# Key and value projection tiles in alternating order, a contiguous operand for the width projection, and a reordered handover from queries to attention

## The chip, the cores and the metric

The kernel runs on one core of one Trainium2 chip. The metric is device time in microseconds (us) of one execution; three executions of the kernel before gave 1304.85 to 1305.49 us, median 1305.32 us.

## The reference, cut to what matters

Four stages run one after the other on 1024 tokens (32 batches of 32): a small encoder, two passes of a bidirectional state-space block ("hydra") with a projection back to 512 columns, attention over 16 cached pages and 32 new tokens per batch, and a small routed network. The change lies at the end of the second stage and in the first half of the third.

```python
# end of the hydra stage; h is (S, B, 128), xmid likewise
alpha = sigmoid(gate1)
h = alpha * xmid + (1.0 - alpha) * h
h = xmid + h
h = h @ w_up.T + b_up                      # "width projection", 128 -> 512
x = x + (x_init + transpose(h))

# attention, B 32, S 32, D 128, HQ 32 query heads, HK 8 key heads
q = einsum('bsd,ed->bse', x, Wq).reshape(B, S, HQ, D)
k = einsum('bsd,ed->bse', x, Wk).reshape(B, S, HK, D)
v = einsum('bsd,ed->bse', x, Wv).reshape(B, S, HK, D)
q = rope(rmsnorm(q, q_norm_w)); k = rope(rmsnorm(k, k_norm_w))
k_all = concat([k_cache[block_table], k]); v_all = concat([v_cache[block_table], v])
o = softmax(mask(q @ k_all.T / sqrt(D))) @ v_all
out = o.reshape(B, S, HQ * D) @ Wo.T
```

## The kernel before, in words

One program text holds one instruction list for each engine; the lists are written by hand and meet at semaphores (`wait_ge` on a count, `then_inc` on completion). Every engine works its list in order, so a wait holds back everything behind it on that engine.

**Width projection (L1666).** After the second hydra pass ScalarE copies the pass's result from PSUM to `u` (L810), once for each half of the tokens. VectorE then multiplies `u` by `alpha[:, 2]` (L1278) and adds `xmid` times `alpha[:, 1]` (L1279). `u` is laid out as sequence position by batch, and the projection wants batch by position, so TensorE reads it with a stride of 32 elements. Eight 128x512 fp32 matmuls follow (the profile counts each as two, x16), one for each half and block of 128 output rows. VectorE adds the bias and the input (L1287), ScalarE rounds the sum to fp16 (L818), GpSimd makes the fp16 rest (L598). Ahead of L1278, ScalarE and VectorE split the first block of key weights into two fp16 parts (L744, L1159).

**Key and value projection.** A tile is 128 tokens by 512 output columns: 12 fp16 matmuls (L1676) into one of PSUM banks 0 to 3. 16 key tiles come first, then 16 value tiles. For a key tile ScalarE squares (L823, L825), VectorE rotates into `ab` (L1295, L1298), sums and takes the reciprocal of the norm (L1302, L1306), GpSimd adds the two halves of the rotation (L606), VectorE multiplies by the norm (`normalise_key`, L1310: one 128x512 multiplication with a broadcast operand), TensorE transposes four heads (L1690), ScalarE and VectorE write the two fp16 parts (L835, L1315). TensorE runs the transposes of key n-2 behind the projection of key n. For a value tile ScalarE and VectorE write the two parts (L881, L1335) into one of four `vo16` buffers, and SP stores it (L460). A bank is free for tile n+4 when `s_ab` (keys) or `s_ve` (values) counts tile n.

The weights come in blocks ("slots") of 512 columns, 8 tiles each: two for keys, two for values, eight for queries, in two landing buffers and two fp16 buffers. `split_weights(n, par)` of ScalarE and VectorE fills one.

Beside this the value cache is turned into fp16 parts in 32 chunks: a load by ScalarE's queue (L842, three chunks ahead), ScalarE (L852), GpSimd (`cache_low`, L601), a store (L847). One chunk goes with each key tile, one with every second value tile, and eight with the first sixteen query tiles. SP stores the keys in two halves of 2 MB (L452) when 12 and when 16 key tiles are done, ahead of the stores of the values.

**Queries.** 64 tiles in four turns, as the key tiles but without the multiplication by the norm: the sums of squares stay in `qss`, and `nrq` (L1404, `place_norms`) gives them to the softmax as a scale per row.

**Handover to attention.** After query tile 63: the square root of all of `qss` (L948, 128x256), its reciprocal and scale (L1398, L1399), `place_norms(0)`, the mask, four tiles of masked scores (L1378), the other three `place_norms`, then the inverses (L1385). TensorE starts the first scores (L1757, L1759) when every query tile is stored in fp16 (`s_po`). ScalarE first waits until all queries are in memory and issues the load of the last two head groups of batch 0 (L976), and then runs the four exponentials (L954), the first of which loads its function table.

## Time and profile before

| | |
|---|---|
| median of three runs | 1305.32 us (1304.85 to 1305.49) |
| the profiled execution's own time | 1304.87 us |
| its span, first to last instruction | 1303.1 us |
| mean granted TensorE clock | 0.961 of full |
| busy share of the span: TensorE, VectorE, ScalarE, GpSimd | 91%, 69%, 57%, 51% |
| chain that ended last: TensorE, VectorE, issue | 79%, 7%, 4% |

The span is 1.8 us shorter than the execution's own time. Busy shares are means over stages with different limits, so the rows further down are read stage by stage. A row of the table of stretches gives for each engine the busy time and in brackets the count of instructions, then the granted TensorE clock (1.00 is full) and what the DMA engines did.

### The profile page before, as it was taken

The page shows a single profiled execution, that of the slowest core. Times are in us where ns is not written, and L with a number is a line of the kernel's source. Part 1 is how long each engine was busy: PE and PEld are TensorE (multiplying, and loading weights), DVE is VectorE, ACT ScalarE, POOL GpSimd, SP SyncE. Part 2 cuts the span into 40 slices and gives each one's busy share as a digit, 9 for nine tenths or more (in the row PEclk, how much of TensorE's full clock was granted, in tenths as well). Part 3 has the DMA queues.
Part 4 walks back from the last instruction along what each step waited for, and adds up shares of the span by engine and source line. Part 5 has one row for each costly group of instructions (what it writes and reads, how often), then busy time and mean ns, then how long its engine had stood idle before and what let it go on. Part 6 is the DMA issues. An engine that isn't in the chain of part 4 may idle for free.

```text
span 1303.1 us, 32853 instructions
## 1 busy us (share of the span) xinstructions
PE 1188.1 (91%) x9497; PEld 772.8 (59%) x9497; DVE 895.1 (69%) x1925; ACT 740.6 (57%) x1691; POOL 664.7 (51%) x1104
## 2 busy tenths in 40 slices
PE   0779897779999999889999999999999998999994
PEld 0544644334455555378888888888888884444442
DVE  4836584785587888778888888888888875332335
ACT  1225553554566775477777777777777774231223
POOL 3711002663367885577777777777777750000020
PEclk9968998989999999889999999999999999999996
DMA  6300000439757763577777777777777788844001
GB/s 140 122 0 1 1 0 33 151 115 300 258 176 224 211 217 94 150 193 211 213 210 210 209 209 210 210 209 209 210 210 211 210 227 246 245 128 132 1 1 66
DMA packets 152926, 207.55 MB, mean 159 GB/s; under 512 B 16545, under 2 KB 106913, under 8 KB 152610
## 3 DMA queue, kind: packets, MB, share of 16 engines
q1 hardware_dynamic: 133746, 180.86, 49.8%
q10 hardware_dynamic: 19120, 25.96, 6.1%
q8 instruction: 29, 0.48, 0.2%
q14 instruction: 31, 0.25, 0.1%
HBM read 154.33 MB, written 52.43 MB: 159 GB/s over the span
## 4 chain that ended last, share of the span: by engine, by line
PE 79%; DVE 7%; issue 4%; ACT 3%; POOL 2%; ACTq 2%; DMA 1%; POOLq 0%; SPq 0%; DVEq 0%
PE psum L1757 13%; PE psum L1786 13%; PE psum L1836 13%; PE psum L1676 12%; PE psum L1771 9%; PE psum L1789 2%; PE psum L1534 2%; PE psum L1690 2%; PE psum L1769 2%; DMA vn_s<-vo 1%; PE psum L1579 1%; PE psum L1666 1%; PE psum L1759 1%; PE psum L1553 1%; DVE condT L1152 1%
## 5 line engine op out<-in xcount | busy, mean ns | idle before, releaser
L1676 PE MATMUL psum<-w,x 128*128 128x512 f16 x1152 | 265.5, 383 | 2.1 <-DVE vo L1335 2.1
L1378 DVE CUSTOM_DVE_ANT_0 prob<-psum,mask,nrow 128x544 f32<-128x544 f32 x256 | 199.5, 779 | 88.1 <-PE psum L1759 85.8
L653 POOL TENSOR_SCALAR prob<-prob,ri 128x544 f32<-128x544 f32 x256 | 184.3, 720 | 109.1 <-DVE ri L1385 99.9
L1757 PE MATMUL psum<-kring,q 128*128 128x512 f16 x768 | 224.5, 383 | 3.5 <-DVE mx L1378 2.0
L962 ACT ACTIVATE phi<-psum 128x512 f16<-128x512 f32 (+1 forms) x256 | 165.9, 649 | 106.5 <-PE psum L1771 106.5
L1786 PE MATMUL psum<-phi,vring 128*128 128x128 f16 x2048 | 206.7, 219 | 1.7 <-DVE plo L1391 1.7
L1391 DVE TENSOR_TENSOR plo<-psum,phi 128x512 f16<-128x512 f32 (+1 forms) x256 | 193.8, 758 | 14.6 <-ACT phi L962 6.4
L954 ACT ACTIVATE prob<-prob,mx 128x544 f32<-128x544 f32 x256 | 191.6, 749 | 6.8
L618 POOL COPY kring<-KT 128x256 f32 x512 | 188.3, 399 | 14.1 <-issue 6.6
L1676 PEld LDWEIGHTS psum<-w,x 128*128 128x128 f16 x1152 | 113.6, 99 | 125.1 <-issue 5.8
L1786 PE MATMUL psum<-plo,vring 128*128 128x128 f16 x1024 | 184.7, 219 | 0.0
L1836 PE MATMUL psum<-wo,o 128*128 128x512 f16 x768 | 166.9, 379 | 2.7 <-DVE o L1443 2.7
L1786 PEld LDWEIGHTS psum<-phi,vring 128*128 128x128 f16 x2048 | 168.1, 98 | 1.9 <-ACT phi L962 1.9
L1771 PE MATMUL psum<-pkb,prob 128*128 128x128 f32 x1024 | 158.8, 278 | 4.0 <-POOL prob L653 4.0
L1759 PE MATMUL psum<-kring,q 128*128 128x32 f16 x768 | 137.6, 179 | 0.0
L1836 PEld LDWEIGHTS psum<-wo,o 128*128 128x128 f16 x768 | 75.1, 98 | 91.9 <-issue 2.9
L1771 PEld LDWEIGHTS psum<-pkb,prob 128*128 128x128 f32 x1024 | 114.4, 142 | 19.5 <-POOL prob L653 4.5
L1757 PEld LDWEIGHTS psum<-kring,q 128*128 128x128 f16 x768 | 75.5, 98 | 68.2 <-issue 6.3
L623 POOL TENSOR_TENSOR ab<-ab 128x512 f32<-128x512 f32 x64 | 81.2, 1269 | 55.0 <-DVE ab L1298 53.9
L698 POOL TENSOR_TENSOR x2T<-x2T,hT 128x4096 f32<-128x4096 f32 x1 | 9.3, 9323 | 181.2 <-DVE hT L1455 181.2
L1786 PEld LDWEIGHTS psum<-plo,vring 128*128 128x128 f16 x1024 | 100.2, 98 | 1.4
L1295 DVE TENSOR_TENSOR ab<-psum,tabs 128x512 f32<-128x512 f32 x80 | 55.0, 687 | 44.2 <-ACT stage L825 35.5
(279 smaller groups left out, 1957.2 us busy)
## 6 DMA issues: line engine op xcount, KB each, us to landing
vring<-vc_s SPq DMA_DIRECT2D x512, 128.0 KB, 3.0
q_s<-stage SPq DMA_DIRECT2D x16, 1024.0 KB, 5.6
o_s<-oring SPq DMA_DIRECT2D x32, 512.0 KB, 2.6
q<-q_s SPq DMA_DIRECT2D x31, 512.0 KB, 3.2
oland<-o_s SPq DMA_DIRECT2D x8, 1792.0 KB, 12.1
KT<-in_vc ACTq DMA_DIRECT2D x32, 256.0 KB, 2.9
vc_s<-KT ACTq DMA_DIRECT2D x32, 256.0 KB, 3.3
wland<-in_wqT SPq DMA_DIRECT2D x8, 1024.0 KB, 10.0
```

The source lines that it names most:

```text
L618: pool.tensor_copy(kring[:, par, n, :], KT[:, ds(page * (HK * S), HK * S)]).then_inc(s_kc, 1)
L653: pool.tensor_scalar(prob[:, slot, :], prob[:, slot, :], ri[:, slot:slot + 1], PSCALE, ALU.mult, ALU.mult).then_inc(s_pn, 1)
L954: act.activation(prob[:, slot, :], prob[:, slot, :], ACT.Exp, bias=mx[:, slot:slot + 1], scale=-1.0, accum_out=rs[:, slot:slot + 1]).then_ ...
L962: act.activation(phi[:, half, LC * u:LC * u + LC + P * u], turned(u), ACT.Copy).then_inc(s_ph, 1)
L1378: dve.tensor_tensor_reduce(out=prob[:, slot, :], in0=score(k), in1=mask[:, k // 8 % 2, :], scale=nrow[:, k // 8 % 2, group(k):group(k) + 1 ...
L1391: dve.tensor_tensor(plo[:, half, at], turned(u), phi[:, half, at], ALU.subtract).then_inc(s_pl, 1)
L1676: mm = pe.matmul(out, lhsT=lhsT, rhs=rhs, start=(k == 0 and a + b == 0), stop=(k == KC - 1 and a == 1))
L1757: pe.matmul(s[:, 0:LC].rearrange("p (a c) -> p a c", c=S), lhsT=q, rhs=kring16[:, par, 0:NPP, l, S * g:S * g + S], start=m == 0, stop=m == 2)
L1759: mm = pe.matmul(s[:, LC:LK], lhsT=q, rhs=kring16[:, par, NPP, l, S * g:S * g + S], start=m == 0, stop=m == 2)
L1771: mm = pe.transpose(bank(4 + u)[:, P * c:P * c + P], prob[:, slot, P * c:P * c + P], G("ident"))
L1786: pe.matmul(o, lhsT=vring[:, par, c, l, D * g:D * g + D], rhs=part[:, half, at], start=(c == 0 and l == 0 and part is phi), stop=False)
L1836: mm = pe.matmul(bank(m), lhsT=o16[:, par, a, r, P * m:P * m + P], rhs=wo16[:, par, b, r, :], start=first and par + r + n == 0, stop=last ...
```

## The change

1. **Order of tiles.** A table `KV_ORDER` sets the order of the 32 key and value tiles: k0 k1, then v0 k2 v1 k3 to v5 k7, then v6 v7 k8 k9, then v8 k10 to v13 k15, then v14 v15. TensorE, ScalarE, VectorE and GpSimd follow it. Banks 0 to 3 go by the place in this order. The slots come in the order key, value, key, value. Slots 2 and 3 are split behind v6 and v7, slot 4 (queries) behind k15, slot 5 at the end. `vo16` moves from `vo` to `KT`.
2. **Key norm.** `normalise_key` is four TENSOR_SCALAR of 128x128 in place of one TENSOR_TENSOR of 128x512.
3. **Stores.** SP stores the first half of the keys behind v13 and the second half behind v15; in between there are only value stores.
4. **Width projection.** ScalarE multiplies by 1 - alpha while it copies `u`; VectorE adds `xmid` half by half and writes the result batch by position into `ub`; TensorE reads it without a stride. The first split of weights comes behind this on VectorE.
5. **Handover.** The norms of the first 56 query tiles are made during tiles 57 and 58, those of the last 8 at the end. `place_norms` of batch 0 is split likewise, that of batch 1 comes behind the inverses, those of 2 and 3 in attention's pairs 1 and 2. A small exponential loads the table ahead. The four exponentials come ahead of the load of the last two head groups. TensorE waits for `s_po` behind the first four tiles of scores.

```diff
-WSLOTS = [("wkT", n) for n in range(2)] + [("wvT", n) for n in range(2)] + [("wqT", n) for n in range(HK)]
+WSLOTS = [(name, n) for n in range(2) for name in ("wkT", "wvT")] + [("wqT", n) for n in range(HK)]
+KV_ORDER = [("k", 0), ("k", 1)] + [t for n in range(6) for t in (("v", n), ("k", n + 2))] + \
+    [("v", 6), ("v", 7), ("k", 8), ("k", 9)] + [t for n in range(8, 14) for t in (("v", n), ("k", n + 2))] + [("v", 14), ("v", 15)]
...
+                if n in (8, 10):
+                    load_weights(4 + (n - 8) // 2)
+                if n == 13:
+                    store_keys(0)
+            store_keys(1)
...
-                    act.activation(u[:, HALF * h:HALF * h + HALF], bank(2 + h), ACT.Copy).then_inc(s_u, 1)
+                    act.activation(u[:, HALF * h:HALF * h + HALF], bank(2 + h), ACT.Copy, scale=alpha[:, ds(i + 2, 1)]).then_inc(s_u, 1)
...
+                    if n == 0:
+                        split_weights(1, 1)
+                    elif n == 15:
+                        split_weights(4, 0)
+                else:
+                    value_high(n)
+                    if n == 14:
+                        key_rms(KTILES - 1)
+                    elif n == 6:
+                        split_weights(2, 0)
+                    elif n == 7:
+                        split_weights(3, 1)
...
+            query_norms(LASTQ, QTURNS * QTILES)
+            act.activation(rs[:, 7:8], eps_qk[:, :], ACT.Exp)
...
+            for n in range(4):
+                exponentials(n, n)
             act.wait_ge(s_qst[0], 16 * (HK + 1))
             act.wait_ge(s_qst[1], 16 * (HK + 1))
             act.wait_ge(s_in[0], 32)
             act.dma_start(q16[:, 0, EARLY:].rearrange("p g l n -> p g (l n)"), q16_s[0, :, EARLY:]).then_inc(s_in[0], 16)
-            for n in range(4):
-                exponentials(n, n)
...
+            for h in range(2):
+                sl = slice(HALF * h, HALF * h + HALF)
+                dve.wait_ge(s_u, 5 + h)
+                dve.scalar_tensor_tensor(out=ub.rearrange("p (b s) -> p s b", s=S)[:, 16 * h:16 * h + 16, :],
+                                         in0=xmid[:, sl].rearrange("p (s b) -> p s b", b=B), scalar=alpha[:, 1:2],
+                                         in1=u[:, sl].rearrange("p (s b) -> p s b", b=B), op0=ALU.mult, op1=ALU.add).then_inc(s_ub, 1)
             split_weights(0, 0)
...
-                x = heads(ab[:, n % 4, 0, :])
-                dve.tensor_tensor(x, x, bc(kms[:, n, :], 2, [P, REP, D]), ALU.mult).then_inc(s_kn, 1)
+                for r in range(REP):
+                    x = ab[:, n % 4, 0, D * r:D * r + D]
+                    dve.tensor_scalar(x, x, kms[:, n, r:r + 1], None, ALU.mult).then_inc(s_kn, 1)
...
-                          rhs=u[:, :].rearrange("p (s b) -> p b s", b=B)[:, 16 * h:16 * h + 16, :],
+                          rhs=ub[:, HALF * h:HALF * h + HALF],
...
+            for at, (kind, n) in enumerate(KV_ORDER):
+                slot = 2 * (n // WTILES) + (kind == "v")
                 if n % WTILES == 0:
-                    next_weights(n // WTILES)
+                    next_weights(slot)
...
+                if at >= 4:
+                    bank_read(at - 4)
+                projected(slot % 2, n, at)
+                if kind == "k" and n >= 2:
+                    turn_heads(n - 2, n - 2, s_kn, REP)
+                elif kind == "v" and n >= 14:
+                    turn_heads(n, n, s_kn, REP)
```

VectorE from the last `utok` of hydra to the norm of the first keys, before (`w` is the split of a weight block, `x2T` the bias and input behind the width projection, `ab` and `kms` belong to a key tile):

```order
L1159 SCALAR_TENSOR_TENSOR w<-wland,w 128x2048
L1278 TENSOR_SCALAR u<-u,alpha 128x1024
L1279 SCALAR_TENSOR_TENSOR u<-xmid,alpha,u 128x1024
L1287 SCALAR_TENSOR_TENSOR x2T<-psum,pka,x2T 128x512 x8
L1295 TENSOR_TENSOR ab<-psum,tabs 128x512
L1298 TENSOR_TENSOR ab<-psum,tabs 128x4x64 x2
L1302 TENSOR_REDUCE kms<-vo 128x2
L1295 TENSOR_TENSOR ab<-psum,tabs 128x512
L1298 TENSOR_TENSOR ab<-psum,tabs 128x4x64 x2
L1302 TENSOR_REDUCE kms<-vo 128x2
L1159 SCALAR_TENSOR_TENSOR w<-wland,w 128x2048
L1306 RECIPROCAL kms<-kms 128x4
```

The same place in the changed kernel, up to the first value tile (its line numbers are those of the changed kernel; `cacc` is `ub`, and `KT` at L1355 is the value buffer):

```order
L1311 SCALAR_TENSOR_TENSOR cacc<-xmid,alpha,u 128x16x32 x2
L1192 SCALAR_TENSOR_TENSOR w<-wland,w 128x2048
L1321 SCALAR_TENSOR_TENSOR x2T<-psum,pka,x2T 128x512 x8
L1329 TENSOR_TENSOR ab<-psum,tabs 128x512
L1332 TENSOR_TENSOR ab<-psum,tabs 128x4x64 x2
L1336 TENSOR_REDUCE kms<-vo 128x2
L1192 SCALAR_TENSOR_TENSOR w<-wland,w 128x2048
...
L1340 RECIPROCAL kms<-kms 128x4
L1345 TENSOR_SCALAR ab<-ab,kms 128x128 x4
L1355 SCALAR_TENSOR_TENSOR KT<-psum,KT 128x512
```

The operand of the width projection is made ahead of the first split; the second split moves from behind the second key tile to behind the first, and value tiles stand between key tiles.

VectorE at the handover, before, from the last fp16 rests of the queries to the inverses:

```order
L1344 TENSOR_TENSOR stage<-psum,stage 128x4x128 x3
L1396 MEMSET mask 128x32 x2
L1398 RECIPROCAL qss<-qss 128x256
L1399 TENSOR_SCALAR qss<-qss 128x256
L1404 COPY nrq<-qss 32x8x8 x4
L1366 COPY nrow<-nrq 128x8
L1368 TENSOR_SCALAR mask<-pkb,intf 128x512
L1378 ISA prob,mx<-psum,mask,nrow 128x544
...
L1404 COPY nrq<-qss 32x8x8 x12
L1385 RECIPROCAL ri<-rs 128x1 x3
```

VectorE at the same place in the changed kernel:

```order
L1392 COPY nrq<-qss 32x7x8 x4
L1401 TENSOR_TENSOR stage<-psum,stage 128x4x128 x2
L1458 MEMSET mask 128x32 x2
L1386 RECIPROCAL qss<-qss 128x32
L1387 TENSOR_SCALAR qss<-qss 128x32
L1392 COPY nrq<-qss 32x8 x4
L1428 COPY nrow<-nrq 128x8
L1430 TENSOR_SCALAR mask<-pkb,intf 128x512
...
L1447 RECIPROCAL ri<-rs 128x1 x3
L1392 COPY nrq<-qss 32x8x8 x4
```

ScalarE at the handover in the changed kernel:

```order
L924 ACTIVATE stage<-psum 128x4x128 x3
L929 ACTIVATE qss<-qss,eps_qk 128x32
L978 ACT_TABLE_LOAD
L978 ACTIVATE rs<-eps_qk 128x1
L984 ACTIVATE prob,rs<-prob,mx 128x544 x4
L1008 DMA q<-q_s 128x512
```

The reciprocal at the end shrinks from 256 to 32 columns, twelve copies move from ahead of the inverses to behind them, the table load moves ahead, and the load of the last two head groups moves behind four exponentials.

## Rows read from the trace of the kernel before

**Rows 1.** Stretches: us, busy (count) of PE, PEld, DVE, ACT, POOL; PEclk; DMA share, GB/s
```profile
228.30:299.10 70.80, 55.60 (x253) 26.51 (x252) 60.07 (x106) 37.25 (x128) 47.08 (x32) 0.93 0.43 142
299.10:343.80 44.70, 42.10 (x198) 19.03 (x195) 20.41 (x28) 18.85 (x31) 14.28 (x10) 1.00 0.94 311
...
537.90:563.90 26.00, 15.91 (x79) 8.37 (x78) 18.25 (x55) 11.04 (x26) 13.84 (x29) 0.61 0.83 206
```
**Rows 2.** The chain that ended last: start us, us, what (pieces from 137 to 377 us)
```profile
137.45 3.45 PE psum L1631 x8
...
214.36 14.12 PE psum L1666 x16
...
242.18 3.85 PE psum L1676 x12
...
373.46 2.59 PE psum L1676 x12
376.49 2.59 PE psum L1676 x12
```
**Rows 3.** Timeline, width projection and first keys: start us, us, engine, line, operation, [idle before <-releaser]
```profile
206.92 0.66 PE L1660 MATMUL psum<-pkb,utok 128*128 128x128 f32 x4 [0.35 <-DVE utok L1272]
208.10 1.90 ACT L744 ACTIVATE w<-wland 128x2048 f16<-128x2048 f32 x1
210.03 2.29 DVE L1159 SCALAR_TENSOR_TENSOR w<-wland,w 128x2048 f16<-128x2048 f32 x1 [3.17 <-ACT w L744]
213.02 1.28 DVE L1279 SCALAR_TENSOR_TENSOR u<-xmid,alpha,u 128x1024 f32<-128x1024 f32 x1
...
216.48 0.75 DVE L1287 SCALAR_TENSOR_TENSOR x2T<-psum,pka,x2T 128x512 f32<-128x512 f32 x1 [2.17 <-PE psum L1666]
...
217.97 1.16 POOL L598 TENSOR_TENSOR x<-x2T,x 128x512 f16<-128x512 f32 x1 [108.75 <-ACT x L818]
...
232.12 0.69 DVE L1295 TENSOR_TENSOR ab<-psum,tabs 128x512 f32<-128x512 f32 x1 [2.84 <-ACT vo L825]
...
241.09 1.09 PE L1690 MATMUL psum<-pkb,ab 128*128 128x128 f32 x4 [4.84 <-DVE ab L1310]
```
**Rows 4.** Groups of instructions, key tiles, 239 to 300 us: busy us, mean ns, idle before
```profile
L1310 DVE TENSOR_TENSOR ab<-ab,kms 128x512 f32<-128x512 f32 x14 | 20.2, 1446 | 0.5
...
L601 POOL TENSOR_TENSOR KT<-KT 128x512 f16<-128x512 f32 x14 | 25.2, 1800 | 0.5 <-ACT KT L852 0.5
...
L1690 PE MATMUL psum<-pkb,ab 128*128 128x128 f32 x56 | 10.0, 305 | 15.2 <-DVE ab L1310 15.2
```
**Rows 5.** The same view, value tiles, 300 to 356 us
```profile
L1335 DVE SCALAR_TENSOR_TENSOR vo<-psum,vo 128x512 f16<-128x512 f32 x16 | 10.8, 688 | 19.7 <-ACT vo L881 19.7
...
L881 ACT ACTIVATE vo<-psum 128x512 f16<-128x512 f32 x16 | 9.5, 597 | 20.3 <-DMA vn_s<-vo 18.7 <-PE psum L1676 1.2 <-issue 0.3
```
**Rows 6.** Short stretches: us, PE busy (count), PEclk, DMA share, GB/s
```profile
210.00:211.00 1.00, 0.00 (x0) 0.72 0.00 0
...
220.00:224.00 4.00, 4.00 (x5) 1.00 0.16 60
```
**Rows 7.** Timeline of the handover
```profile
544.46 1.74 DVE L1398 RECIPROCAL qss<-qss 128x256 f32<-128x256 f32 x1
...
548.42 0.79 DVE L1378 CUSTOM_DVE_ANT_0 prob<-psum,mask,nrow 128x544 f32<-128x544 f32 x1 [0.23 <-DVE mask L1368]
...
550.04 0.38 ACTq L976 DMA_DIRECT2D q<-q_s  x1
...
558.43 0.63 PE L1757 MATMUL psum<-kring,q 128*128 128x512 f16 x1
```
**Rows 8.** DMA issues, 536 to 560 us: KB each, median us to landing
```profile
q<-q_s ACTq DMA_DIRECT2D x1, 128.0 KB, 4.3
vnew<-vn_s SPq DMA_DIRECT2D x4, 32.0 KB, 4.4
```
**Rows 9.** Timeline: SP's last issues for the values of batch 0
```profile
556.18 0.78 SPq L506 DMA_DIRECT2D vnew<-vn_s  x2
```

More of the change, by code:

```diff
@@ L447, in _, with store_keys @@
             kv = k16_s.rearrange("b p n -> p b n")
-            for h in range(2):
+            def store_keys(h):
                 sp.wait_ge(s_po, 12 + 4 * h)
@@ L914, in act_queries @@
                     slot = 4 + 2 * i + n // WTILES
-                    if n % WTILES == 1 and not (isinstance(i, int) and slot == len(WSLOTS) - 1):
+                    if n % WTILES == 1 and 5 < slot + 1 < len(WSLOTS):
                         split_weights(slot + 1, n // WTILES + 1)
@@ L1412, in _ @@
                 masked_scores(n, 0, n)
[L1413 to L1414 removed]
             for n in range(3):
                 inverse(n, n)
+            place_norms(1, 0, HK)
             def dve_turn(i):
                 for j in range(8):
+                    if isinstance(i, int) and i == 0 and j in (1, 2):
+                        place_norms(j + 1, 0, HK)
                     if j % 4 == 0 and not (isinstance(i, int) and 2 * i + j // 4 + 1 >= B):
```

219 lines of the change are left out of this document (113 added, 106 removed).

## The prediction

> **What bounds the kernel now.** I read the table of stretches first, then the chain that ended last, then timelines of the three places that the change touches. Attention and everything behind it keep their instructions, so three stretches matter. In the key stretch TensorE is busy 55.6 of 70.8 us at a mean clock of 0.93, while VectorE is busy 60.1; in the value stretch TensorE is busy 42.1 of 44.7 us and VectorE only 20.4 [rows 1]. So keys wait for VectorE: TensorE stood 15.2 us ahead of the transposes, for the multiplication by the norm, which takes 1.45 us [rows 4]. Values are bound by TensorE, and VectorE idles. The reader should see in the chain what TensorE alone needs: 2.59 us for the 12 matmuls of a tile, and 3.03 us from one query tile to the next, with the transposes (376.49 less 373.46) [rows 2]. The same 12 took 3.85 us at 242 us [rows 2], behind a gap of 4.84 us [rows 3]. The granted clock falls in such gaps: TensorE's last work of the hydra stage ended at 207.6 [rows 3], and between 210 and 211 us the mean is 0.72 with TensorE empty [rows 6], so the clock passes from 1.00 (2.4 GHz) to 0.50 (1.2 GHz) there, some 2.9 us behind the last work. The third place is the handover, 26.0 us with TensorE busy 15.9 at a clock of 0.61 [rows 1].
>
> **Term 1, the width projection.** Now it starts at 214.36 and takes 14.12 us for 16 passes, 0.88 each [rows 2]. Eight passes of the same shape without a stride took 3.45 us, 0.43 each (L1631) [rows 2]. The clock isn't the reason, since it was 1.00 in the middle of them [rows 6] and 5 passes in 4 us are 0.8 each still; I put the factor of two down to the stride. In the changed kernel ScalarE's second copy of `u` ends near 208.2 (it is followed by L744 at 208.10 [rows 3], the two overlapping slightly). VectorE makes `ub` in two halves. Their price isn't shown, since they write with a stride of 32 elements: half of L1279's 1.28 us [rows 3] is 0.64, twice that 1.28. The first half of the tokens is done early; the second ends at 208.9 to 209.5. TensorE starts at 209.2 and ends at 209.2 + 16 x 0.43 = 216.1. Its clock holds, because it stood only 1.6 us.
>
> VectorE is the next to be late: its split (L1159) waits for ScalarE's (208.1 + 1.9 = 210.0) and takes 2.29 us [rows 3], to 212.4, and only then come the eight sums L1287. The first is done at 213.15. From a sum's start to its fp16 rest's start on GpSimd are 217.97 - 216.48 = 1.49 us, and the rest takes 1.16 [rows 3]. So the first rest runs 213.9 to 215.0, and GpSimd needs 1.2 for each further one. Key tile 0 needs four of them: 215.0 + 3 x 1.2 = 218.6. It started at 228.3, right behind the projection (214.36 + 14.12 = 228.5). **Term 1: 9.7 us earlier.** Whether `ub` costs 0.64 or 1.28 doesn't matter, because the split covers it; if that cover were gone, 0.6. The Trainium skill's page "SBUF — State Buffer" has a note on SBUF's 16-byte lines: a strided access that enters a new line with each element pays. By it VectorE's strided writes would sit at the dear end, 1.28, and the sum would not change.
>
> **Term 2, keys and values.** Before: 228.3 to 343.8, 115.5 us [rows 1]. TensorE alone needs 16 x 3.03 for keys and 16 x 2.59 for values, 89.9 us. Does anything else bind a pair (one key, one value, 5.62 us)? VectorE was busy 60.1 us for 16 keys and two splits, which is at most 3.75 a key, and a value adds 0.69 [rows 5]: 4.4, under 5.62 even if the four 128x128 multiplications cost no less than the one of 1.45. GpSimd, 47.1 us over 16 keys and chunks [rows 1], has 2.94 for a key and half a chunk more (0.9): 3.8. ScalarE, 37.3 us [rows 1], has 2.33 a key, a value 0.60 [rows 5], half a chunk 0.3, splits about 0.5: 3.8. So TensorE binds, and the price of the four small multiplications falls out. Between 0 and 0.36 each (a quarter of 1.45) both ends are hidden.
>
> The order still leaves four waits, worked out from the splits (ScalarE 1.90, then VectorE 2.29 [rows 3], not together):
> - v0 needs slot 1, which is split behind the squares of k0. k0 ends at 221.2; from a tile's end to VectorE's start are 1.2 us for the squares (228.3 + 2.6 to 232.12 [rows 3]); splits 1.9 and 2.3: 226.6, with the steps from engine to engine 226.7. k1 ends at 223.8. **2.9 us.**
> - k8 needs slot 2, split behind v6: 0.6 + 1.9 + 2.3 behind its end and some 0.4 from engine to engine, and only v7 (2.6) covers it. **2.6**, and 0.8 more where k8 and k9 stand together and the transposes of k7 wait for VectorE.
> - Slot 4 is split behind k15. VectorE comes to the last value rest about 9.3 us behind k15's end, where TensorE has 6.5 us of work. **2.9** ahead of the first query tile.
>
> That is 9.2 us. Three of these gaps, and that of 2.5 us between the width projection and k0, last about as long as TensorE had stood when its clock fell (2.9 [rows 3, 6]), so each may or may not end in a fall. A fall costs 3.85 - 2.59 = 1.3 us [rows 2]; I take two, 2.6, and keep none and four for the range. New length 89.9 + 9.2 + 2.6 = 101.7. **Term 2: 13.8 us less.**
>
> The waits for the stores of the values (18.7 us of ScalarE's time, L881 [rows 5]) go: the four buffers now last four pairs, 22 us, not four values, 10, and the 2 MB of keys no longer stand ahead of them. What is late next is the stores of the keys; the first is issued some 13 us ahead of its first reader, and I cost it at nothing. The same page of the Trainium skill says that VectorE in a mode that uses both port pairs and GpSimd lock each other out for a whole instruction. The row on it here is L601, which took 1.80 us in the mean against 1.16 for the like L598 [rows 4, 3]. By that rule each key's four multiplications could wait up to 1.2 us for `cache_low`, which the pairs hide (transposes have 2 us to spare), and only k7 and k15 would show: the sum would be 2 us smaller.
>
> **Term 3, queries and handover.** The 64 query tiles run at 3.03 us each, bound by TensorE; the early norms put some 1.8 us on VectorE in tile 58 (1.74 x 224 / 256, and the scale), hidden by three tiles of banks, at most 1 us if not. At the end VectorE's reciprocal falls from 1.74 us [rows 7] to about 0.3, and the copies behind it by an estimated 0.6, so the first masked scores start at 546.4 in place of 548.42; four exponentials then end by 552, and the inverses no longer wait for twelve copies. By that alone the first transposes would come 5 us earlier. But two loads hold it. The last two head groups were asked for at 550.04 [rows 7]; now this comes behind the fourth exponential's issue, at 551.3 to 552.0, and lands 4.3 us later [rows 8]: 555.6 to 556.3. The sixth tile of scores (L1757 at 558.43 [rows 7]) can't start before, a gain of 2.1 to 2.8. And SP's list is unchanged: the last values of batch 0 are issued by 557.0 [rows 9] and land 4.4 later [rows 8], at 561.4; TensorE first used them at 563.9, where the stretch in rows 1 ends: a gain of at most 2.5. **Term 3: 2.5 us less**; bounds 0 (new copies in pairs 1 and 2 eat it) and 5.
>
> **Sum.** 9.7 + 13.8 + 2.5 = 26.0 us off the profiled execution's own 1304.9, which is 0.4 under the median of 1305.3: **1279 us.**
>
> **The rivals.**
> - *Smoother.* ScalarE and VectorE split earlier than I laid it out, or the clock holds in the gaps. Without the falls and with half of the 9.2 us: 1279 - 2.6 - 4.6 = 1272; with all of it gone 1267. For it: the splits' order is by hand. Against it: each wait above is bound to an end of a tile. Chance 0.15.
> - *The stride isn't the reason.* If a pass stays at 0.88 us, the projection ends at 209.2 + 14.1 = 223.3 and term 1 shrinks to 5.0: 1284. For it: the operands differ in tile too. Chance 0.08.
> - *A bound in the pairs.* A pair at 6.2 us and not 5.62, by ports or by ScalarE, which also issues the cache's DMAs, over 14 pairs: 8 us less gain, 1287; with the lock's 2, 1289. For it: GpSimd's L601 already stretches. Chance 0.15.
> - *Slower: the cache stream.* The stage also carries 24 chunks. At a DMA share of 0.94 the value stretch did 8 in 44.7 us, 5.6 each [rows 1]; if the store of values, chunks and key stores together hold that pace, the stage takes 24 x 5.6 = 134 us, 32 more than 101.7: 1311. It decides from 5.3 us a chunk on. Against it: the key stretch did one in about 4.4 us at a share of 0.43 [rows 1], and the stage's 22 MB (12 of chunks, 4 of values, 4 of weights, 2 of keys) in 102 us are 216 GB/s, where 311 was reached [rows 1]. Chance 0.04.
>
> **How the numbers follow.** The forecast has 0.58, its own range 1273 to 1284. The range reaches to the low end of *smoother* (1267) and to the high end of the pair bound (1289), with the bounds of term 3 inside; outside are the slow case and part of both tails, about 0.15. A measurement of this kernel tells some 0.2% (2.6 us) from no change. Faster: 0.95; the same: 0.01; slower: 0.04.
>
> **What would show it.** Passes of the width projection near 0.43 us and k0 near 218.6; the first query tile near 320; gaps ahead of v0, k8 and the first query tile of 2 to 3 us each, and no wait of ScalarE for `vn_s`; handover 2.5 us shorter, with TensorE's sixth scores waiting for the load of `q`. A first query tile past 330 would say that pairs are bound by something else; passes at 0.88, that the stride was innocent; a handover 5 us shorter, that the loads don't hold it.

## The result, and the profile after

| | before | after |
|---|---|---|
| median us (lowest to highest, 4 executions each) | 1305.4 (1304.85 to 1305.81) | 1292.5 (1291.83 to 1294.95) |
| ratio, 95% interval | | 0.9905 (0.9888 to 0.9922) |
| the profiled execution's own time; span | 1304.9; 1303.1 | 1292.95; 1291.2 |

The change is faster, by 12.9 us, half of the 26.0 forecast, and 3.5 us above the end of the range. The traces, cut at the same places, say where it went. Places are the last TensorE work of hydra, k0's first matmul, the first query tile, the last query tile's projection, the first weighted sum of values, and the end of attention's last one.

| stretch | before us | after us | change | forecast |
|---|---|---|---|---|
| start to the end of hydra | 207.6 | 208.4 | +0.8 | 0 |
| hydra to k0 (term 1) | 20.7 | 11.0 | -9.7 | -9.7 |
| keys and values (term 2) | 115.5 | 112.3 | -3.2 | -13.8 |
| query tiles | 194.3 | 194.2 | -0.1 | 0 |
| handover (term 3) | 25.9 | 24.6 | -1.3 | -2.5 |
| attention | 515.0 | 515.3 | +0.3 | 0 |
| behind attention | 224.2 | 225.5 | +1.3 | 0 |
| span | 1303.1 | 1291.2 | -11.9 | -26.0 |

Of the 14.1 us that are missing, 10.6 are in keys and values, 1.2 in the handover, and 2.3 in stretches for which no change was forecast.

The stretches of the kernel after, keys and values and then the handover, show what limits them (columns as in [rows 1]; the second starts, as its like there does, with the transposes behind the last query tile's projection, just ahead of the table's place).

```profile
219.40:331.70 112.30, 96.34 (x448) 45.40 (x449) 100.25 (x180) 55.32 (x158) 53.52 (x44) 0.95 0.61 199
525.70:550.50 24.80, 16.01 (x80) 8.57 (x79) 17.39 (x54) 10.96 (x26) 13.59 (x28) 0.66 0.82 204
```

VectorE is busy 100.25 of the 112.3 us of keys and values. Before, the key stretch and the value stretch had 60.07 and 20.41, 80.5 together [rows 1]. TensorE has 96.34 busy. The groups of the stretch from 232 to 334 us name the work that grew (busy us, mean ns, idle before).

```profile
L1345 DVE TENSOR_SCALAR ab<-ab,kms 128x128 f32<-128x128 f32 x61 | 40.6, 723 | 0.5
L612 POOL TENSOR_TENSOR KT<-KT 128x512 f16<-128x512 f32 x22 | 25.2, 1155 | 3.9 <-ACT KT L866 3.9
L1743 PE MATMUL psum<-pkb,ab 128*128 128x128 f32 x64 | 10.2, 282 | 8.5 <-DVE ab L1345 8.5
```

One of the four small multiplications by the key norm takes 723 ns in the mean, so four take 2.9 us where one 128x512 took 1.45 [rows 4]. GpSimd's `cache_low` in turn fell from 1800 ns [rows 4] to 1155. The timeline of two keys shows how (rows of VectorE, GpSimd and TensorE; those of ScalarE are left out).

```profile
243.15 1.27 POOL L619 TENSOR_TENSOR ab<-ab 128x512 f32<-128x512 f32 x1 [3.24 <-DVE ab L1332]
...
243.52 3.41 DVE L1345 TENSOR_SCALAR ab<-ab,kms 128x128 f32<-128x128 f32 x4
244.38 2.27 POOL L612 TENSOR_TENSOR KT<-KT 128x512 f16<-128x512 f32 x2
246.84 0.68 DVE L1350 TENSOR_TENSOR stage<-psum,stage 128x512 f16<-128x512 f32 x1
...
246.98 0.66 PE L1743 MATMUL psum<-pkb,ab 128*128 128x128 f32 x4 [0.61 <-DVE ab L1345]
...
249.46 1.27 POOL L619 TENSOR_TENSOR ab<-ab 128x512 f32<-128x512 f32 x1 [2.82 <-DVE ab L1332]
249.63 0.16 DVE L1340 RECIPROCAL kms<-kms 128x4 f32<-128x4 f32 x1
249.83 2.48 DVE L1345 TENSOR_SCALAR ab<-ab,kms 128x128 f32<-128x128 f32 x4
250.69 1.16 POOL L612 TENSOR_TENSOR KT<-KT 128x512 f16<-128x512 f32 x1
```

The ends of the instructions tell it. The four begin at 243.52 beside GpSimd's addition for the next key (L619), which ends at 244.42. Then two rests of cache chunks stand at GpSimd, until 246.65, and the four are done at 246.93, a quarter of a microsecond behind. At 249.83 only one rest follows the addition, and the four take 2.48, so a GpSimd instruction more is worth 0.93. A key with one chunk and a key with two take turns (one chunk goes with each key, one with every second value). The first of the four alone takes 0.98 us, that is until the addition has ended.

```profile
243.52 0.98 DVE L1345 TENSOR_SCALAR ab<-ab,kms 128x128 f32<-128x128 f32 x1
```

With this VectorE has hardly any idle time left in a pair (from 285.0 to 320.5 us it is busy 34.74 of 35.5), and pairs take 5.6 and 6.4 us in turn (from one key's transposes to the next: 5.62, 6.39, 5.67, 6.39, 5.67), 5.95 in the mean of these. TensorE's gaps in keys and values, from the timeline, are these.

```profile
228.11 7.03 PE L1729 MATMUL psum<-w,x 128*128 128x512 f16 x24 [3.37 <-DVE w L1192]
...
274.34 5.28 PE L1729 MATMUL psum<-w,x 128*128 128x512 f16 x12 [3.84 <-issue]
284.92 0.66 PE L1743 MATMUL psum<-pkb,ab 128*128 128x128 f32 x4 [2.18 <-DVE ab L1345]
...
325.95 0.66 PE L1743 MATMUL psum<-pkb,ab 128*128 128x128 f32 x4 [2.27 <-DVE ab L1345]
330.80 0.66 PE L1743 MATMUL psum<-pkb,ab 128*128 128x128 f32 x4 [1.60 <-DVE ab L1345]
331.70 7.93 PE L1729 MATMUL psum<-w,x 128*128 128x512 f16 x36 [0.25 <-issue]
```

The gaps ahead of v0 and k8 are the forecast ones, k8's longer (3.84 against 2.6). The 12 matmuls behind it take 5.28 us and not 2.59. ScalarE no longer waits for `vn_s` in this stretch, as forecast.

The width projection went as laid out but for the clock: `ub` takes 2.04 us in two halves (1.0 each), and 16 passes 8.83 us with their first part at the lower clock.

```profile
208.34 2.04 DVE L1311 SCALAR_TENSOR_TENSOR cacc<-xmid,alpha,u 128x512 f32<-128x512 f32 x2 [0.65 <-ACT u L824]
...
210.43 8.83 PE L1719 MATMUL psum<-cacc,pka 128*128 128x512 f32 x16 [2.04 <-DVE cacc L1311]
...
219.40 0.81 PE L1729 MATMUL psum<-w,x 128*128 128x512 f16 x3
```

At the handover the sixth tile of scores waits for the load of `q`, as forecast, and comes 18.5 us behind the transposes that follow the last query tile's projection (544.21 less 525.7), where it came after 20.5 (558.43 [rows 7] less 537.9).

```profile
539.60 0.33 ACTq L1008 DMA_DIRECT2D q<-q_s  x1
...
544.21 0.61 PE L1806 MATMUL psum<-kring,q 128*128 128x512 f16 x1 [2.92 <-DMA q<-q_s]
```

### The profile page after: what moved, and what is told of

It is laid out like the page before. It is cut to its first block, busy times and chain, and to the rows that moved or that the text cites. A ratio compares the mean times of both kernels' runs of the same rounds, so it can differ in the third digit from the quotient of the medians.

```text
span 1291.2 us, 32917 instructions
## 1 busy us (share of the span) xinstructions
PE 1182.8 (92%) x9497; PEld 773.4 (60%) x9497; DVE 918.1 (71%) x1980; ACT 740.8 (57%) x1693; POOL 653.8 (51%) x1104
## 4 chain that ended last, share of the span: by engine, by line
PE 84%; DVE 6%; issue 3%; ACT 3%; ACTq 1%; POOL 1%; DMA 1%; POOLq 0%; DVEq 0%
PE psum L1729 15%; PE psum L1806 13%; PE psum L1835 13%; PE psum L1886 13%; PE psum L1820 9%; PE psum L1743 2%; PE psum L1838 2%; PE psum L1587 2%; PE psum L1632 2%; PE psum L1818 2%; DVE ab L1345 1%; PE psum L1626 1%; PE psum L1808 1%; PE psum L1606 1%; DVE condT L1185 1%
```

## The experiments

Theory L: a multiplication of VectorE on tiles in SBUF and an SBUF instruction of GpSimd exclude each other for a whole instruction; each of the four is a new start at which it can lose, so the price hangs on the number of instructions and on what GpSimd has waiting. Theory S: small instructions are dear by themselves. Theory R: the alternating order binds at 6 us a pair whatever the norm costs. All runs are compared with the kernel before on the same chip; where two of them are compared with each other, it is by stretches of the trace, since the end of hydra, up to which they are the same, lay between 206.9 and 212.5 us.

**One multiplication again** (`e1_tt`), on the changed kernel:

```diff
-                for r in range(REP):
-                    x = ab[:, n % 4, 0, D * r:D * r + D]
-                    dve.tensor_scalar(x, x, kms[:, n, r:r + 1], None, ALU.mult).then_inc(s_kn, 1)
+                x = heads(ab[:, n % 4, 0, :])
+                dve.tensor_tensor(x, x, bc(kms[:, n, :], 2, [P, REP, D]), ALU.mult).then_inc(s_kn, REP)
```

> The changed kernel with the key norm as one 128x512 TENSOR_TENSOR again (1.45 us a key before), everything else kept. Theory L (the four small TENSOR_SCALARs cost 2.5 to 3.4 us a key, because each waits for a whole GpSimd instruction, and that makes VectorE the bound of a key-value pair at 6.0 us): a pair falls to 5.62, keys and values from 112.3 us to about 104, the time to 1283 to 1286. Theory S (they are dear by themselves, four instructions with their own start-up): the same here. Theory R (the alternating order itself binds, by banks or by ScalarE): a pair stays at 6.0 and the time at 1292.

Measured: 1284.1 us (1282.88 to 1287.65), ratio to before 0.9827 (0.979 to 0.9863). Every pair takes 5.62 us, and k0 to the first query tile 102.4 us (220.68 to 323.06), where the forecast had 101.7. Its gaps:

```profile
229.39 5.34 PE L1728 MATMUL psum<-w,x 128*128 128x512 f16 x24 [3.37 <-DVE w L1192]
270.70 4.26 PE L1728 MATMUL psum<-w,x 128*128 128x512 f16 x12 [2.27 <-issue]
279.22 0.66 PE L1742 MATMUL psum<-pkb,ab 128*128 128x128 f32 x4 [1.06 <-DVE ab L1344]
317.42 0.66 PE L1742 MATMUL psum<-pkb,ab 128*128 128x128 f32 x4 [1.25 <-DVE ab L1344]
322.14 0.66 PE L1742 MATMUL psum<-pkb,ab 128*128 128x128 f32 x4 [1.48 <-DVE ab L1344]
323.06 7.93 PE L1728 MATMUL psum<-w,x 128*128 128x512 f16 x36 [0.25 <-issue]
```

3.37 + 2.27 + 1.06 + 1.25 + 1.48 + 0.25 = 9.7 us, against 9.2 forecast. R falls. And the one multiplication shows the lock too, in its own timeline:

```profile
242.75 1.27 POOL L619 TENSOR_TENSOR ab<-ab 128x512 f32<-128x512 f32 x1 [2.79 <-DVE ab L1332]
242.91 0.17 DVE L1340 RECIPROCAL kms<-kms 128x4 f32<-128x4 f32 x1
243.17 1.39 DVE L1344 TENSOR_TENSOR ab<-ab,kms 128x512 f32<-128x512 f32 x1
243.97 2.72 POOL L612 TENSOR_TENSOR KT<-KT 128x512 f16<-128x512 f32 x2
```

It begins at 243.17, the addition ends at 244.02, and it is done at 244.56: some 0.85 us of waiting and 0.54 of work. GpSimd's two rests then take 2.72 and not 2.27, since the first of them waited for it.

**Four small ones in the kernel before** (`e2_before_ts`), everything else as it was:

```diff
-                x = heads(ab[:, n % 4, 0, :])
-                dve.tensor_tensor(x, x, bc(kms[:, n, :], 2, [P, REP, D]), ALU.mult).then_inc(s_kn, 1)
+                for r in range(REP):
+                    x = ab[:, n % 4, 0, D * r:D * r + D]
+                    dve.tensor_scalar(x, x, kms[:, n, r:r + 1], None, ALU.mult).then_inc(s_kn, 1)
```

> The kernel before with only the key norm changed to four 128x128 TENSOR_SCALARs. L and S: VectorE already binds the key tiles at 3.76 us each, so each key grows by 1.0 to 2.0 us and the time by 16 to 30, to 1321 to 1335. R: within 3 us of 1305, since the price of the norm would not matter.

Measured: 1320.3 us (1318.32 to 1323.09), ratio 1.0099 (1.0062 to 1.0136). A key now takes 5.1 us in the mean (4.8 and 5.4 in turn) against 3.76. The four take 2.48 in place of 1.45; the rest of the growth is the clock's, since every second key's 12 matmuls stand behind a gap of 2.2 us and take 4.3, and VectorE waits 0.57 for their result. From k0 to the last query tile the trace has 327.2 us against 309.8. The rows of the group, 235 to 300 us:

```profile
L1311 DVE TENSOR_SCALAR ab<-ab,kms 128x128 f32<-128x128 f32 x48 | 27.9, 640 | 0.4
...
L601 POOL TENSOR_TENSOR KT<-KT 128x512 f16<-128x512 f32 x13 | 18.7, 1440 | 0.3 <-ACT KT L852 0.3
```

So this part of the change, alone, makes the kernel slower, by 14.5 us, a little under the 16 that I had as the least. It costs 17.4 us of trace here and 9.9 in the alternating order (below), which hides about half of it.

**The norm on ScalarE** (`e3_act_norm`), on the changed kernel: the same four multiplications, by another engine.

```diff
+            def key_normalise(n):
+                act.wait_ge(s_kr2, n + 1)
+                act.wait_ge(s_add, n + 1)
+                for r in range(REP):
+                    x = ab[:, n % 4, 0, D * r:D * r + D]
+                    act.activation(x, x, ACT.Copy, scale=kms[:, n, r:r + 1]).then_inc(s_kn, 1)
...
-                for r in range(REP):
-                    x = ab[:, n % 4, 0, D * r:D * r + D]
-                    dve.tensor_scalar(x, x, kms[:, n, r:r + 1], None, ALU.mult).then_inc(s_kn, 1)
```

> The changed kernel with the four multiplications of a key on ScalarE (four 128x128 ACTIVATEs with a scale per row, about 0.2 us each) in place of VectorE. L and S: VectorE falls to about 3.6 us a pair, TensorE binds at 5.62, keys and values take 98 to 104 us, the time 1278 to 1284, below the run with the one TENSOR_TENSOR by 0 to 4 us. R: 1292 or more, as ScalarE gets another 1 us a pair.

Measured: 1289.7 us (1286.88 to 1292.75), ratio 0.987 (0.9832 to 0.9907). One takes 390 ns in the mean on ScalarE beside a GpSimd that has 1259 for its rests, and pairs are back at 5.62 us. Keys and values take 106.3 us (219.74 to 326.04): the gap ahead of k8 is 3.13 with 12 matmuls in 4.18 behind it, and waits of 2.17 and 1.49 for ScalarE stand at the end. Stage and time are above what I expected (98 to 104, 1278 to 1284): the pairs came as L and S say, the waits at the turns and the lower clock behind two gaps were not in it (24 matmuls behind the gap ahead of v0 take 7.03 us, in `e1_tt` 5.34). On ScalarE the four don't wait for GpSimd: they take 1.28 us beside its addition, and 1.28 at 323.20, where GpSimd stands still. That says nothing yet about small instructions on VectorE; the next run does.

**A short rest on GpSimd** (`e4b_short_rest`), on the changed kernel, four small ones kept. The kernel leaves out the low part of the cached values; ScalarE fills it with a copy, an instruction more for each chunk:

```diff
-                pool.tensor_tensor(vcut[c % OUT16][:, 1, :], vland[c % LAND], vcut[c % OUT16][:, 0, :],
+                pool.tensor_tensor(vcut[c % OUT16][:, 1, 0:16], vland[c % LAND][:, 0:16], vcut[c % OUT16][:, 0, 0:16],
...
+                act.activation(vcut[c % OUT16][:, 1, :], vland[c % LAND], ACT.Copy)
```

> The changed kernel with its four 128x128 multiplications kept, but GpSimd makes the fp16 rest of a chunk of the value cache for only 16 of its columns, and ScalarE fills the rest part with a plain copy of the loaded chunk; so the low parts of the cached values are not those of the reference. In the changed kernel the four take 2.5 to 3.4 us a key (0.72 us each in the mean), and k0 to the first query tile take 112.3 us. Theory L (each small TENSOR_SCALAR of VectorE that meets a GpSimd instruction waits until that one has ended): with most of GpSimd's 1.16 us instruction gone the four take 0.9 to 1.3 us a key, except where they still meet the addition of the two rotation halves; pairs of key and value take 5.6 us, and the stage is 4 to 9 us shorter. Theory S (small instructions are dear by themselves): the four stay at 2.4 us or more a key and pairs at 6.0.

Measured, one execution: 1287.1 us. Every pair takes 5.62 us, the four take 1.57 us in the pairs, and keys and values 102.5 us.

```profile
246.93 1.27 POOL L619 TENSOR_TENSOR ab<-ab 128x512 f32<-128x512 f32 x1 [4.18 <-DVE ab L1333]
247.09 0.17 DVE L1341 RECIPROCAL kms<-kms 128x4 f32<-128x4 f32 x1
247.29 1.57 DVE L1346 TENSOR_SCALAR ab<-ab,kms 128x128 f32<-128x128 f32 x4
248.15 0.22 POOL L612 TENSOR_TENSOR KT<-KT 128x16 f16<-128x16 f32 x1
```

The same instructions on VectorE, and GpSimd's alone made shorter, took 0.9 to 1.8 us off a key. The 1.57 us left are above the 0.9 to 1.3 I had written, because all of them meet the addition first (until 248.20). S falls as the main cause. A part of it is true: where GpSimd stands still, the four take 0.88 us (at 329.87 in the changed kernel), and the one large has 0.54 of work (`e1_tt`).

**Four and two TENSOR_TENSORs** (`e10_four_tt`, `e12_two_tt`), on the changed kernel. Is it the kind of instruction, or the number of its starts?

```diff
-                    dve.tensor_scalar(x, x, kms[:, n, r:r + 1], None, ALU.mult).then_inc(s_kn, 1)
+                    dve.tensor_tensor(x, x, kms[:, n, r:r + 1].to_broadcast([P, D]), ALU.mult).then_inc(s_kn, 1)
```

```diff
+                for r in range(0, REP, 2):
+                    x = heads(ab[:, n % 4, 0, :])[:, r:r + 2, :]
+                    dve.tensor_tensor(x, x, bc(kms[:, n, r:r + 2], 2, [P, 2, D]), ALU.mult).then_inc(s_kn, 2)
```

> The changed kernel with each of the four TENSOR_SCALARs of 128x128 written as a TENSOR_TENSOR of 128x128 with a broadcast operand; the count of instructions and the elements stay. If the lock belongs to the kind of instruction (TENSOR_SCALAR on one fp32 operand waits for GpSimd's whole instruction, TENSOR_TENSOR shares the port and both stretch): the four take 1.4 to 1.9 us a key, GpSimd's rest of a chunk grows from 1.16 us to about 1.5, pairs take 5.6 us, and the time is within 3 us of the 1284 of the kernel with one TENSOR_TENSOR. If the count of instructions is what costs (theory S, or a lock met anew at every start of an instruction of any kind): 2.4 us or more a key, pairs at 6.0, and the time stays at 1292.

> The changed kernel with the key norm as two TENSOR_TENSORs of 128x256. One of 128x512 took 1.39 us in a pair, four of 128x128 2.62 or 3.57 us. Theory L (a start of VectorE on tiles in SBUF waits for the GpSimd instruction that runs, and a waiting GpSimd instruction goes in between two of VectorE's): the first waits 0.8 us for the addition of the rotation halves, the second 1.2 us for one rest of a chunk, so the two take 2.3 to 2.6 us for each key, whether one chunk stands at GpSimd or two; VectorE then needs about 5.6 us a pair, pairs take 5.6 to 5.7 us and the time is 1284 to 1287. If each further instruction only adds a fixed cost (2.95 less 1.39 over three: 0.5 us), the two take 1.9 us.

Measured, one execution each: 1292.4 and 1291.3 us. Four take 3.57 or 2.62 us a key, a little more than the TENSOR_SCALARs, in the first kernel; two take 2.42 for each key shown, whether one chunk follows or two, in the second.

```profile
243.35 3.57 DVE L1345 TENSOR_TENSOR ab<-ab,kms 128x128 f32<-128x128 f32 x4
244.20 2.37 POOL L612 TENSOR_TENSOR KT<-KT 128x512 f16<-128x512 f32 x2
```

```profile
243.52 2.42 DVE L1345 TENSOR_TENSOR ab<-ab,kms 128x256 f32<-128x256 f32 x2
244.32 2.64 POOL L612 TENSOR_TENSOR KT<-KT 128x512 f16<-128x512 f32 x2
```

So the kind of operation, which I had suspected, doesn't matter. The first start waits for the end of the addition, 0.85 us. At a boundary behind it a GpSimd rest that stands ready goes in between, for 0.93 us (3.41 less 2.48), and with two instructions there is one such boundary, with four there are enough for both rests. With 0.88 us of work for four (what they took beside an idle GpSimd, at 329.87 in the changed kernel) that gives 0.85 + 0.88 + 0.93 = 2.66 and, with two chunks, 3.59, against 2.62 and 3.57 measured; for two, whose work lies between 0.54 and 0.88, 2.3 to 2.7, against 2.42. The sum is good to some 0.2 us: for four TENSOR_SCALARs it gives the same 2.66 and 3.59, where 2.48 and 3.41 were measured, and without a rest 1.73, where `e4b_short_rest` had 1.57. The time of `e12_two_tt` missed its expectation (1284 to 1287): its pairs take 5.62 to 5.83 us, as expected, but the keys' chain still ends later at the turn, so that the gap ahead of k8 is 3.84 and the transposes two tiles on wait 2.26, with matmuls at the lower clock behind both; keys and values take 109.3 us. What more starts cost is thus largely outside the steady pairs. Of the 6.9 us against `e1_tt`, 1.7 are not theirs: they are the lower clock behind the gap ahead of v0, which stands before the first multiplication by the norm.

**The stride put back** (`e5_strided`), on the changed kernel, `ub` in `u`'s order:

```diff
-                dve.scalar_tensor_tensor(out=ub.rearrange("p (b s) -> p s b", s=S)[:, 16 * h:16 * h + 16, :],
+                dve.scalar_tensor_tensor(out=ub[:, sl].rearrange("p (s b) -> p s b", b=B),
...
-                          rhs=ub[:, HALF * h:HALF * h + HALF],
+                          rhs=ub.rearrange("p (s b) -> p b s", b=B)[:, 16 * h:16 * h + 16, :],
```

> The changed kernel with ub written in u's own order, so that TensorE again reads the operand of the width projection with a stride of 32 elements; all else stays, the early place of the projection too. Stride theory: a pass takes 0.86 to 0.88 us at the full clock, in place of 0.43, the 16 passes take 13.8 to 14.1 us in place of 8.8, key tile 0 starts 4.5 to 5 us later relative to the end of the hydra stage (16 in place of 11.0), and the time is about 1297. Rival (the pass was slow because of the operand's tile or the place, not the stride): passes stay at 0.43 and nothing changes.

Measured: 1298.6 us (1296.24 to 1301.12), ratio 0.9932 (0.9907 to 0.9957). The 16 passes take 14.02 us, 0.88 each, and k0 comes 15.5 us behind hydra, in place of 11.0.

```profile
209.38 0.75 DVE L1311 SCALAR_TENSOR_TENSOR cacc<-xmid,alpha,u 128x512 f32<-128x512 f32 x1 [0.17 <-ACT u L824]
...
210.18 14.02 PE L1719 MATMUL psum<-cacc,pka 128*128 128x512 f32 x16 [1.66 <-DVE cacc L1311]
```

The stride it is; 4.5 us of term 1 are the stride's, the other 5.2 the earlier place. The strided passes don't depend on the clock: from 211.7 to 215.1 us, at a granted clock of 0.51, and from 215.2 to 218.6, at 1.00, TensorE begins a pass every 0.86 us. Those without a stride do: the 16 take 8.83 us in the changed kernel, in part at 0.50, and 7.13 in `e1_tt`, at 1.00 throughout. Without it a half of `ub` takes 0.75 on VectorE, with it 1.0: the strided side costs VectorE 0.3 a half where it cost TensorE half a microsecond a pass.

**The load one exponential earlier** (`e6_load_earlier`), on `e1_tt`:

```diff
-            for n in range(4):
+            for n in range(3):
                 exponentials(n, n)
...
             act.dma_start(q16[:, 0, EARLY:].rearrange("p g l n -> p g (l n)"), q16_s[0, :, EARLY:]).then_inc(s_in[0], 16)
+            exponentials(3, 3)
```

> The kernel with one multiplication by the key norm (1284.1 us), with the load of the last two head groups of batch 0 issued between the third and the fourth exponential in place of behind the fourth. Load theory (the sixth tile of scores waits for this load, and all behind it follows): the load lands about 1.2 us earlier, the sixth tile of scores starts 1.2 us earlier behind the last query tile, and so does the first weighted sum: time 1283. Rival (the values of batch 0 and the low clock set the end of the handover): the sixth scores start earlier, but the first weighted sum and the end do not move by more than 0.3 us.

Measured: 1284.9 us (1281.64 to 1286.62), ratio 0.9814 (0.9791 to 0.9838), by time not to be told from `e1_tt`. From the last query tile to the first weighted sum the trace has 22.8 us against 25.3 in `e1_tt` and 24.6 in the changed kernel. The sixth scores come 17.1 us behind the transposes that follow the last query tile's projection, against 19.1 in `e1_tt` and 18.5 in the changed kernel. Not all of that is the edit's: the load is issued 12.5 us behind them in place of 13.3 and 13.9, 0.8 to 1.4 earlier, near the 1.2 expected, and in `e1_tt` it took 5.8 us from issue to use where the two others took 4.7 and 4.6. What waits next is the second bound that the prediction named, the values of batch 0:

```profile
536.93 0.61 PE L1806 MATMUL psum<-kring,q 128*128 128x512 f16 x1 [1.65 <-DMA q<-q_s]
542.78 0.23 PE L1835 MATMUL psum<-phi,vring 128*128 128x128 f16 x1 [0.38 <-DMA vnew<-vn_s]
```

In the profiled execution (1286.1 us) hydra ended 2.5 us later than in that of `e1_tt` (1285.2), which hides the gain between these two; the other executions have no trace.

**Splits of weights earlier** (`e7_early_splits`, slot 1 and slot 2; `e8_slot1_early`, slot 1 alone), on `e6_load_earlier`. The same lines are moved on ScalarE and on VectorE: that of slot 1 from behind the first key tile to behind the loop over the width projection's sums, that of slot 2 from behind v6 to behind the squares of k7.

```diff
+            split_weights(1, 1)
...
-                    if n == 0:
-                        split_weights(1, 1)
+                    if n == 7:
+                        split_weights(2, 0)
...
-                    elif n == 6:
-                        split_weights(2, 0)
```

> One multiplication by the key norm, the load between the third and the fourth exponential, and two splits of weights earlier: slot 1 behind the sums of the width projection in place of behind the first key tile, slot 2 ahead of the norm of key 6 in place of behind value tile 6. If the gaps ahead of v0 and k8 are what the places of the splits make them (3.4 us with a clock fall of 1.7 behind it, and 2.3 us): both gaps are under 0.5 us, keys and values take 95 to 97 us in place of 102.4, and the time is about 1276 (1272 to 1279). Rival (what the split displaces on VectorE comes late in its place: the rotation of k0, the norm of k6): new waits ahead of the first transposes and a stage of 99 us or more, 1280.

> The kernel with both early splits, with the split of slot 2 put back behind value tile 6; only slot 1 is split early, behind the sums of the width projection. If the lost part of the kernel with both was the split of slot 2 alone (it pushed the norm of k6, and with the split of slot 3 behind it the rotation of k8, so that TensorE stood 4.2 us), the gap ahead of v0 stays closed, the gap ahead of k8 is 2.3 us again, keys and values take 97.5 to 99 us in place of 102.4, and the time is 1279 to 1282. Rival (closing a gap early only moves the wait to k8, whose split ends when it did): the stage stays at 102 us and the time at 1284.

Measured: 1286.9 us (1280.91 to 1288.87), ratio 0.9835 (0.9807 to 0.9862), with both splits early. The gaps ahead of v0 and k8 are gone (0 and 0.30), and k8 starts 45.4 us behind k0 where it took 51.7. But VectorE's next split, of slot 3, now stands between the last value rest and the rotation of k8, and waits for ScalarE:

```profile
273.35 2.29 DVE L1192 SCALAR_TENSOR_TENSOR w<-wland,w 128x2048 f16<-128x2048 f32 x1 [1.11 <-ACT w L757]
...
275.56 0.68 DVE L1330 TENSOR_TENSOR ab<-psum,tabs 128x512 f32<-128x512 f32 x1
...
278.86 1.11 PE L1741 MATMUL psum<-pkb,ab 128*128 128x128 f32 x4 [4.21 <-DVE ab L1345]
279.32 0.68 DVE L1330 TENSOR_TENSOR ab<-psum,tabs 128x512 f32<-128x512 f32 x1
...
279.76 4.47 PE L1727 MATMUL psum<-w,x 128*128 128x512 f16 x10
```

All of the gain is given back: keys and values take 102.3 us, as without the edit (102.6 in `e6_load_earlier`), and not the 95 to 97 expected; what came is the rival. With slot 1 alone it is 1281.8 us (1278.85 to 1285.43), ratio 0.9819 (0.9795 to 0.9843), with 99.7 us for keys and values, 0.7 above what I expected, since a gap of 1.27 ahead of v0 stays. It beats both kernels, and its trace has the shortest stage and span (1277.1, of the fastest of its six executions); its interval overlaps those of `e1_tt` and `e6_load_earlier`.

## Why the prediction was right or wrong

**Faster, but outside the range: the failed step is in term 2.** It said that with TensorE binding a pair at 5.62 us "the price of the four small multiplications falls out. Between 0 and 0.36 each (a quarter of 1.45) both ends are hidden". The upper end was the cost of one large instruction divided by four. But of L1310's 1.45 us some 0.9 was not work: it was one wait for the GpSimd instruction beside it, which ends at 253.43, 0.89 us behind L1310's start, in the kernel before.

```profile
252.17 1.26 POOL L606 TENSOR_TENSOR ab<-ab 128x512 f32<-128x512 f32 x1 [0.92 <-DVE ab L1298]
...
252.54 1.45 DVE L1310 TENSOR_TENSOR ab<-ab,kms 128x512 f32<-128x512 f32 x1
```

A wait isn't divided with the elements; it can come anew at each start. The four cost 0.72 each, 2.9 a key, twice the bound of 1.45, and VectorE then has no time left in a pair of 5.9 us, where I had it busy for at most 4.4. With one multiplication the same order takes 102.4 us where I had 101.7, and the time 1284.1 where I had 1279.

**The rule was at hand and was given the wrong multiplicity.** What the runs show here: VectorE's SBUF multiplications end with the GpSimd instruction they meet, and one start, two starts and four starts take 1.39, 2.42 and 3.57 us. The Trainium skill's page "SBUF — State Buffer" (section "SBUF: two separate sides") says the same: the shared ports are an exclusive lock held for a whole instruction, for a VectorE operation in a two-port mode, and also for one with two SBUF inputs against a GpSimd operation that reads SBUF. The second case agrees with the traces, where the TENSOR_TENSORs wait until the addition has ended (`e1_tt`, `e10_four_tt`, `e12_two_tt`); which mode the TENSOR_SCALARs ran in no run shows, but they wait in the same way (243.52 to 244.50). In the prediction I let the lock come once a key, for at most 1.2 us, against `cache_low` alone; it came up to three times, and against the addition of the rotation too. I read L601's mean of 1.80 as GpSimd being the one that loses, while the same lock was already in VectorE's row.

**The rival "a bound in the pairs"** is the case that came in, by ports as it said, at 5.9 us a pair and not 6.2. It gave 1287 to 1289 and the time was 1292.5. It priced the pairs alone, and at too much: 14 pairs at 0.6 are 8 us, where 11 spacings lost 3.5; what it left out, the turns, the handover and the stretches outside, came to more. Against `e1_tt` the changed kernel loses 9.9 us in keys and values. The steady pairs (11 spacings of one key's transposes to the next, 65.3 us against 61.9) are 3.5 of it. The rest is at the turns: the matmuls behind the gap ahead of v0 take 7.03 in place of 5.34 (1.7), the gap ahead of k8 grew from 2.27 to 3.84 (1.6) and the 12 matmuls behind it from 4.26 to 5.28 (1.0), the transposes two tiles on wait 2.18 in place of 1.06 (1.1), and those at the end 2.27 and 1.60 in place of 1.25 and 1.48 (1.1). The 1.7 are not the multiplications' doing. The gap ahead of v0 is 3.37 in both and stands before the first of them, and the 24 matmuls behind such a gap took 7.03 in `e6_load_earlier` too, with its one multiplication, and 5.34 in `e10_four_tt`, with four. Against `e6_load_earlier`, where this is equal, the loss is 9.7; there the 12 matmuls behind the gap of 2.27 ahead of k8 took 2.75.

**Term 1 was right in its size, 9.7 us,** and the stride is the reason for its share (`e5_strided`). One step was off and cost nothing: the passes took 8.83 us and not 6.9, in part at the lower clock, though I had the clock hold. k0 waited for GpSimd's rests as laid out: in `e1_tt`, where the clock did hold behind the same gap of 2.03 and the passes took 7.13, it came 11.0 us behind hydra too, 1.83 behind the projection's end. A half of `ub` took 1.0 us, inside the bounds of 0.64 and 1.28; without its stride it takes 0.75 (`e5_strided`), so the stride costs VectorE something, as the Trainium skill's note on 16-byte lines (page "SBUF — State Buffer", section "Door 1: The DMA port swizzle") has it, though not as much as the end at which I put it by that note.

**The four gaps of term 2** came, in `e1_tt`, much as they were laid out: 3.37 for 2.9, 2.27 and 1.06 for 2.6 and 0.8, and 2.98 for 2.9, the last in three waits, most of it ahead of the last transposes and not of the first query tile. Of the clock falls `e1_tt` had one behind such a gap, for 4.26 - 2.75 = 1.5 us (two at 1.3 were taken); the changed kernel had two, behind the gap of 3.37 for 1.7 and behind the longer one of 3.84 for 5.28 - 2.75 = 2.5.

**Term 3: 1.3 in place of 2.5.** The sixth scores came 2.0 earlier, by the load that was named. The first weighted sum came only 1.3 earlier, since 0.7 was lost between the two, on the same instructions at a lower clock: the 5.47 us of before (558.43 to 563.9) had a granted clock of 0.67, the 6.25 of after (544.21 to 550.46) one of 0.59. Issuing the load once more 0.8 to 1.4 earlier brought the sixth scores 1.4 to 2.0 earlier and then the wait for the values (`e6_load_earlier`).

**Not forecast: 1.3 us behind attention.** The output projection has the same instructions. Its first 5.5 us, before and after, in the table of stretches:

```profile
1081.60:1087.00 5.40, 5.36 (x25) 2.47 (x26) 0.13 (x1) 1.91 (x1) 0.00 (x0) 1.00 0.64 200
```

```profile
1068.40:1074.00 5.60, 5.54 (x19) 2.24 (x20) 0.07 (x1) 1.91 (x1) 0.00 (x0) 0.72 0.70 214
```

Ahead of both TensorE stood 2.72 us; the granted clock stayed at 1.00 in one and fell in the other, for 6 matmuls fewer in about the same time. The stretch behind attention took 224.1 to 224.2 us in the kernel before, `e2_before_ts`, `e10_four_tt` and `e8_slot1_early`, and 225.5 to 226.8 in the eight others, with the same instructions. So it can stay away with the change in place. The two traces without the alternating order both lack it and two of the ten with it do; whether the change makes it likelier stays open. The same gap of 2.72 us ended in a fall or not (as that of 2.27 ahead of k8, with 12 matmuls in 4.26 us behind it in `e1_tt` and in 2.75 in `e8_slot1_early`), and the forecast had no term for it in stretches that the change leaves alone.

## What to carry to other kernels

- Before an operation is split into smaller ones, read its row beside the other engine's: if it ends shortly behind an instruction of GpSimd's, part of its duration is a wait, and a wait can be paid again at every start. A quarter of the duration is no upper bound for a quarter of the work.
- A chain that grows by a microsecond is priced twice: in the steady state, where another engine may cover it, and at each turn of the order, where it stands in line behind a split of weights and can bring a clock fall with it.
- A gap is closed by moving work to where the engine is idle for as long as the work takes (slot 1 behind the sums), not merely earlier (slot 2 and slot 3): then the next item in the list carries the wait.

## What the runs showed of the hardware that was not expected

- VectorE loses again at each boundary of its instructions: while it is between two multiplications, the GpSimd instruction that waits goes first. In 2.62 and 3.57 us for four (`e10_four_tt`) VectorE works about 0.9. GpSimd, on the other side, hardly loses: 1155 ns for its rest beside four small ones, 1592 beside one large.
- VectorE instructions with an operand in PSUM (L1350, L1355: 0.68 us) kept their duration beside the same GpSimd instructions in every kernel.
- TensorE reads a fp32 operand of 512 columns with a stride of 32 elements at 0.88 us a pass in place of 0.43 at the full clock. At the lower clock (0.51, `e5_strided`) the strided pass takes no longer, and the one without a stride 0.84 (two passes from 211.39 to 213.07 in the changed kernel, at 0.50). VectorE writes 128x512 with that stride at 1.0 us in place of 0.75.
